# A decoder layer on one core: another order of the work up to the first FFN tile and on GpSimd

## The edit

- GpSimd takes the power of half 0 (`inverse_deviation_2(0)`) ahead of the six indirect stores, not behind them. It no longer scales z; in the FFN loop it adds the outputs at other points, the last three of them late.
- The transposes of x1 go to other PSUM banks (half 0 to 4 and 5, half 1 to 6 and 7), so they no longer wait for the copies of the cross-attention's probabilities out of banks 0 and 1; that wait moves to `mix`. The transposes of the gate and up weights now share banks 6 and 7.
- z divided by its scale (`z_values`) is made by VectorE, four operations a half. Before, GpSimd made six of the eight tiles and ScalarE two. The rounding of a half (`round_z`) goes in two parts, one tile and three tiles.
- ScalarE squares x1 by pairs of tiles, the first pair ahead of the second exponential; the squares of half 1's deviations come ahead of its transposes.
- VectorE does `weighted_values(1, (1, 2))` ahead of `add_cross`, `up_difference` behind `z_scales(0)`, and `add_projection(1, 1)` inside the first turn of the loop.
- At the end, the down product of the last tile but one has a bank of its own, and VectorE scales the product of the tile before it after the last rounding.

```diff
@@ -163,10 +163,12 @@
         bank = [es.enter_context(nc.psum_tensor(f"bank{i}", [P, 512], F32)) for i in range(8)]
         FFN_BANKS = [(0, 1), (2, 3)]
         QT_BANK, DOWN_BANK = 6, 7
+        LAST_DOWN_BANKS = {NT - 2: 3, NT - 1: 5}
         X1_BANKS = [(6, 7), (4, 5)]
         XM_BANKS = [(0, 1), (6, 7)]
         QX_BANKS = [(0, 1), (4, 5)]
-        DOWN_T_BANKS, WEIGHT_BANKS = (0, 1), [(2, 3), (6, 7)]
+        DOWN_T_BANKS, WEIGHT_BANKS = (0, 1), [(6, 7), (6, 7)]
+        X1T_BANKS = [(4, 5), (6, 7)]
         QKV_BANKS = [(0, 1, 2, 3), (2, 3, 4, 5)]


...
@@ -375,20 +377,11 @@
                         qwdT_file[0:n, t, :], None,
                     ).then_inc(qwdT_stored, 16)

-            def z_over_scale(h):
-                gp.wait_ge(z_inv_ready, h + 1)
-                gp.wait_ge(dev_ready, (h + 1) * SEQ)
-                gp.wait_ge(x1_out, 2 * h + 2)
-                for n in range(h * SEQ + (2 if h == 0 else 0), (h + 1) * SEQ):
-                    gp.tensor_scalar(z_val[:, n, :], dev_sb[:, n, :], z_inv[:, n:n + 1], 1.0,
-                                     ALU.mult, ALU.mult).then_inc(z_val_ready, 1)
-
             over_scale(0)
             context_probabilities()
             over_scale(1)
+            inverse_deviation_2(0)
             file_down_rows()
-            inverse_deviation_2(0)
-            z_over_scale(0)
             inverse_deviation_3(0)

             def scale_silu(n):
@@ -407,17 +400,20 @@

             gp.wait_ge(wsb_in, 48)
             scale_silu(0)
-            for n in range(NT + 1):
-                if n == 1:
-                    inverse_deviation_2(1)
-                if n + 1 < NT:
-                    scale_silu(n + 1)
-                if n == 1:
-                    z_over_scale(1)
-                if n == 2:
-                    inverse_deviation_3(1)
-                if 3 <= n:
-                    add_output(n - 3)
+            scale_silu(1)
+            inverse_deviation_2(1)
+            scale_silu(2)
+            scale_silu(3)
+            inverse_deviation_3(1)
+            for n in range(SEQ, NT):
+                scale_silu(n)
+                if n < NT - 1:
+                    add_output(n - SEQ)
+            gp.wait_ge(qt_ready, NT - 2)
+            add_output(NT - 5)
+            add_output(NT - 4)
+            gp.wait_ge(qt_ready, NT + 1)
+            add_output(NT - 3)


         @block.tensor
@@ -479,6 +475,7 @@
             def mix(h, u):

                 pe.wait_ge(x1T_out, 2 * h + u + 1)
+                pe.wait_ge(probsT_out, 3 + u)
                 for j in range(2):
                     s = 2 * u + j
                     n = h * SEQ + s
@@ -576,8 +573,10 @@
                 pe.wait_ge(qtT_out, n + 1)
                 if n == 0:
                     pe.wait_ge(qwdT_in, 32)
-                b = DOWN_BANK if n < NT - 1 else 5
-                if 1 <= n < NT - 1:
+                b = LAST_DOWN_BANKS.get(n, DOWN_BANK)
+                if n == NT - 2:
+                    pe.wait_ge(t_ready, 2 * NT)
+                elif 1 <= n < NT - 2:
                     pe.wait_ge(o1_ready, n)
                 for t in range(FT):
                     if n == NT - 1 and t == FT // 2:
@@ -686,31 +685,30 @@
             cross_T(2)
             cross_T(3)
             for u in range(2):
-                pe.wait_ge(probsT_out, 3 + u)
-                residual_T(0, (0, 1), u)
+                residual_T(0, X1T_BANKS[0], u)
             mix(0, 0)
             mix(0, 1)
             pe.wait_ge(w_row_out, 1)
+            pe.wait_ge(x1_out, 2)
             weights_T(0)
-            pe.wait_ge(x1_out, 2)
-            weights_T(1)
-            pe.wait_ge(qwT_out, 4)
             attention_T(1, (2, 3), 0)
             attention_T(1, (2, 3), 1)
             project(1, 0)
+            pe.wait_ge(qwT_out, 4)
+            weights_T(1)
             pe.wait_ge(x2_ready, 2)
             rounded_T(0, 0, QX_BANKS[0][0])
             rounded_T(0, 1, QX_BANKS[0][1])
             pe.wait_ge(attT_out, 4)
             gate(0)
             up(0)
+            gate(1)
             project(1, 1)
-            gate(1)
             pe.wait_ge(qwT_out, 6)
-            for u in range(2):
-                residual_T(1, (6, 7), u)
+            residual_T(1, X1T_BANKS[1], 0)
             gate(2)
             up(1)
+            residual_T(1, X1T_BANKS[1], 1)
             mix(1, 0)
             mix(1, 1)
             pe.wait_ge(x2_ready, 4)
...
@@ -769,11 +767,10 @@
                     act.activation(dev_sb[:, n, :], x2_sb[:, n, :], ACT.Identity, bias=row_sum[:, 1, n:n + 1],
                                    scale=-float(HID)).then_inc(dev_ready, 1)

-            def squares_of_x1(h):
-
-                for n in range(h * SEQ, (h + 1) * SEQ):
-                    if n % 2 == 0:
-                        act.wait_ge(x1_out, n // 2 + 1)
+            def squares_of_x1(h, u):
+
+                act.wait_ge(x1_out, 2 * h + u + 1)
+                for n in range(h * SEQ + 2 * u, h * SEQ + 2 * u + 2):
                     act.activation(squares[:, n, :], x1_sb[:, n, :], ACT.Square, bias=row_sum[:, 0, n:n + 1],
                                    scale=-float(HID), accum_out=row_var[:, 0, n:n + 1]).then_inc(var_ready[0], 1)

...
@@ -838,11 +834,8 @@
             def z_over_scale(h):
                 act.wait_ge(dev_ready, (h + 1) * SEQ)
                 act.wait_ge(z_inv_ready, h + 1)
-                act.wait_ge(x1_out, 2 * h + 2)
                 for n in range(h * SEQ, (h + 1) * SEQ):
                     magnitude(z_big[:, n, :], dev_sb[:, n, :], z_inv_big[:, n:n + 1]).then_inc(z_big_ready, 1)
-                    if n < 2:
-                        copy(z_val[:, n, :], dev_sb[:, n, :], scale=z_inv[:, n:n + 1]).then_inc(z_val0_ready, 1)

             def z_T(h, part, b):
                 act.wait_ge(qxT_ps, 2 * h + part + 1)
...
@@ -930,9 +924,10 @@
                     act.activation(xa_exp[:, i, :], bank[4 + s][:, t * 256:(t + 1) * 256], ACT.Exp,
                                    bias=negmax[:, i:i + 1], accum_out=xa_sum[:, i:i + 1]).then_inc(xexp_done, 1)
             attention_out(0, 1, 1)
-            over_scale(1)
-            for s in range(2, SEQ):
-                keys_values(1, s)
+            keys_values(1, 2)
+            over_scale(FT, FT + 2)
+            keys_values(1, 3)
+            over_scale(FT + 2, WT)
             down_weights_out(0)
             down_weights_out(1)
             act.wait_ge(w_row_ps, 1)
@@ -940,29 +935,33 @@
             cross_out(0)
             cross_out(1)
             cross_out(2)
+            squares_of_x1(0, 0)
+            pair_out(x1T, 0, 0, X1T_BANKS[0], x1T_ps, x1T_out)
             exp_scores(1)
             cross_out(3)
-            half_T(x1T, 0, (0, 1), x1T_ps, x1T_out)
-            squares_of_x1(0)
+            pair_out(x1T, 0, 1, X1T_BANKS[0], x1T_ps, x1T_out)
+            squares_of_x1(0, 1)
             act.activation(warm[:, :], ones[:, 0:1], ACT.Silu)
-            gate_up_weights(0)
             deviations(0)
             squares_of_deviations(0)
+            attention_out(1, 0, 2)
             z_over_scale(0)
-            attention_out(1, 0, 2)
+            attention_out(1, 1, 3)
+            gate_up_weights(0)
+            z_T(0, 0, QX_BANKS[0][0])
             gate_up_weights(1)
-            attention_out(1, 1, 3)
-            z_T(0, 0, QX_BANKS[0][0])
             z_T(0, 1, QX_BANKS[0][1])
             silu(0)
             silu(1)
-            half_T(x1T, 1, (6, 7), x1T_ps, x1T_out)
-            squares_of_x1(1)
+            for u in range(2):
+                pair_out(x1T, 1, u, X1T_BANKS[1], x1T_ps, x1T_out)
+                squares_of_x1(1, u)
             for n in range(NT + 1):
                 if n == 1:
                     deviations(1)
                 if n == 2:
                     z_over_scale(1)
+                    squares_of_deviations(1)
                 if n + 2 < NT and n in (1, 3, 4, 5):
                     silu(n + 2)
                 if n == NT - 1:
@@ -972,8 +971,6 @@
                     z_T(1, 1, QX_BANKS[1][1])
                 if n < NT - 1:
                     t_over_scale(n)
-                if n == 2:
-                    squares_of_deviations(1)
                 if n >= 1:
                     t_T(n - 1)
                 if n in (0, 2):
@@ -1142,14 +1139,20 @@
                 step(v.reciprocal(z_inv[:, sl], z_step[:, sl]))
                 v.tensor_scalar(z_inv_big[:, sl], z_inv[:, sl], SHIFT, None, ALU.mult).then_inc(z_inv_ready, 1)

+            def z_values(h):
+                dve.wait_ge(z_inv_ready, h + 1)
+                for n in range(h * SEQ, (h + 1) * SEQ):
+                    v.tensor_scalar(z_val[:, n, :], dev_sb[:, n, :], z_inv[:, n:n + 1], None, ALU.mult
+                                    ).then_inc(z_val_ready, 1)
+
             def round_z(h):
-                sl = slice(h * SEQ, (h + 1) * SEQ)
-                dve.wait_ge(z_big_ready, (h + 1) * SEQ)
-                big = z_big[:, sl, :]
```

(58 more changed lines are left out.)

## The program it belongs to

```python
def decoder(x, ctx):                                    # x: 4 x 256 x 256, float32
    x1 = x + attention(norm(x))                         # causal over the 4 positions, 16 heads, 4 key heads
    z = norm(x1)
    query, key = ctx @ Wq.T + bq, ctx @ Wk.T + bk       # ctx: 4 x 256 x 128
    x2 = x1 + z @ softmax(query @ key.T).T
    return x2 + ffn(norm(x2))

def ffn(z):                                             # 704 inner features
    qz, sz = fp8(z / row_scale(z)), row_scale(z)        # the scale is the row's largest magnitude / 448
    g, u = (qz * sz) @ q(w_gate).T, (qz * sz) @ q(w_up).T
    t = silu(g) * u
    qt, st = fp8(t / row_scale(t)), row_scale(t)
    return (qt * st) @ q(w_down).T                      # q(w): each row of w rounded with its own scale
```

## Baseline

| | before |
|---|---|
| median of 3 runs (lowest to highest) | 124.75 us (123.94 to 126.32) |
| profiled execution: own time / span | 124.2 us / 122.4 us |
| VectorE busy | 101.6 us (83%) |
| TensorE busy | 90.3 us (74%), mean granted clock 0.888 |
| ScalarE busy | 83.4 us (68%) |
| GpSimd busy | 62.3 us (51%) |
| six indirect stores of GpSimd | 7.3 us, 1221 ns each |
| GpSimd's scaling of z (L383) | 3.7 us, 626 ns each |

### Profiler output for the unedited kernel

How to read it: one execution, slowest core, us unless ns; L and a number is a source line. 1 busy time by engine, 2 the same in 40 slices (tenths; PEclk the granted TensorE clock), 3 DMA queues, 4 the chain that set the end, 5 groups by cost and what they waited for, 6 DMA issues and landing times.

```text
span 122.4 us, 1742 instructions
## 1 busy us (share of the span) xinstructions
PE 90.3 (74%) x509; PEld 66.6 (54%) x509; DVE 101.6 (83%) x205; ACT 83.4 (68%) x195; POOL 62.3 (51%) x97
## 2 busy tenths in 40 slices
PE   3857999979999949919999993252847566186980
PEld 3736666649969728719877682130424343144950
DVE  0468899999979999089574997989999999999962
ACT  3046878394899459957964699890595997747730
POOL 7067890019469988811905546068006977432300
PEclk9999999999999999995899999955586799955599
DMA  2999940000000046230000000000000011111012
GB/s 81 266 384 308 296 145 0 5 0 0 3 3 0 5 104 239 58 101 17 0 0 0 5 0 0 0 0 0 0 0 3 17 37 34 43 48 43 0 43 86
DMA packets 8403, 7.26 MB, mean 59 GB/s; under 512 B 1565, under 2 KB 7786, under 8 KB 8394
## 3 DMA queue, kind: packets, MB, share of 16 engines
q1 hardware_dynamic: 7466, 6.79, 18.3%
q0 software_dynamic: 192, 0.36, 0.9%
q10 hardware_dynamic: 736, 0.00, 0.3%
HBM read 5.74 MB, written 1.42 MB: 58 GB/s over the span
## 4 chain that ended last, share of the span: by engine, by line
PE 14%; ACT 13%; DVE 13%; issue 11%; POOL 4%; DVEq 0%; ACTq 0%; POOLq 0%
PE bank L585 3%; PE bank L475 3%; PE bank L463 2%; PE bank L593 2%; ACT area L861 2%; DVE area L1052 2%; ACT t_big L755 2%; ACT area L752 2%; PE bank L534 2%; DVE t_sb L1175 2%; ACT qtT L752 2%; POOL x_sb L383 2%; DVE x_sb L1151 2%; POOL area L401 1%; ACT squares L785 1%
## 5 line engine op out<-in xcount | busy, mean ns | idle before, releaser
L401 POOL TENSOR_TENSOR area<-area,wsb_gu 128x352 f32<-128x352 f32 x16 | 15.8, 1011 | 10.9 <-ACT area L861 7.6
L534 PE MATMUL bank<-qguT,qxT 128*128 128x352 bf16 x64 | 15.1, 375 | 2.0 <-DVE x_sb L1132 1.8
L585 PE MATMUL bank<-qwdT,qtT 128*128 128x256 bf16 x48 | 8.8, 334 | 9.4 <-ACT qtT L752 9.4
L463 PE MATMUL bank<-ident,area 128*128 128x128 f32 x80 | 11.3, 304 | 2.9 <-DVE area L1052 2.8
L463 PEld LDWEIGHTS bank<-ident,area 128*128 128x128 f32 x80 | 10.6, 214 | 3.6 <-DVE area L1052 3.3
L363 POOL TENSOR_SCALAR wgu_sb<-wgu_sb,w_inv 128x256 f32<-128x256 f32 x11 | 7.3, 679 | 8.7 <-ACT w_big L755 8.7
L585 PEld LDWEIGHTS bank<-qwdT,qtT 128*128 128x128 bf16 x48 | 4.8, 115 | 12.1 <-ACT qtT L752 11.1
L861 ACT ACTIVATE area<-area,z_scale 128x352 f32<-128x352 f32 x16 | 8.4, 580 | 4.2 <-DVE area L1163 2.8
L534 PEld LDWEIGHTS bank<-qguT,qxT 128*128 128x128 bf16 x64 | 6.9, 116 | 7.3 <-DVE x_sb L1132 2.2
L450 PE MATMUL bank<-wqkvT,z1T 128*128 128x384 f32 (+1 forms) x32 | 10.5, 483 | 0.0
L755 ACT ACTIVATE t_big<-t_sb,t_inv 128x704 bf16<-128x704 f32 x8 | 7.0, 879 | 4.4 <-DVE t_inv L1192 4.4
(11 more groups left out here) (134 smaller groups left out, 251.9 us busy)
## 6 DMA issues: line engine op xcount, KB each, us to landing
out_dram<-x_sb SPq DMA_DIRECT2D x8, 128.0 KB, 1.7
wd_sb<-in_L_ffn_w_down_dram SPq DMA_DIRECT2D x2, 352.0 KB, 5.5
wsb_gu<-scale_rows SPq DMA_DIRECT2D x2, 352.0 KB, 3.8
wgu_sb<-in_L_ffn_w_gate_dram SPq DMA_DIRECT2D x1, 640.0 KB, 7.9
wgu_sb<-in_L_ffn_w_up_dram SPq DMA_DIRECT2D x1, 640.0 KB, 6.0
x_sb<-in_x_dram SPq DMA_DIRECT2D x2, 256.0 KB, 3.8
x_sb<-in_x_dram SPq DMA_DIRECT2D x1, 512.0 KB, 6.7
ctx_sb<-in_ctx_dram SPq DMA_DIRECT2D x1, 512.0 KB, 8.2
```

Source lines behind the costliest of these rows:

```text
L401: gp.tensor_tensor(sg[:, n % 2, cols], sg[:, n % 2, cols], wsb_gu[:, 1, cols], ALU.mult).then_inc(sg_scaled, 1)
L463: last = pe.matmul(bank[banks[u]][:, (2 * c + j) * P:(2 * c + j + 1) * P], pv[:, h, first_pair[q] + k, c * P:(c + 1) * P], ident[:, :], st ...
L534: last = pe.matmul(bank[FFN_BANKS[k][a]][:, 0:FH], qxT[:, n, c, :], qguT[:, c, a, k * FH:(k + 1) * FH], start=(c == 0), stop=(c == KC - 1))
L585: last = pe.matmul(bank[b][:, 0:HID], qtT[:, n % 2, t, :], qwdT[:, t, :], start=(t == 0), stop=(t == FT - 1))
```

## Timing with the edit

The edit saved 4.1% of the run time.

The changed kernel takes 119.03 us (median of 4 runs, 118.7 to 120.07) against 124.47 us before (median of 4, 123.94 to 126.32). The ratio is 0.9591, with a 95% interval of 0.9505 to 0.9677: faster by 4.1%, some 5.1 to 5.4 us. The profiled execution took 118.7 us, its span is 116.9 us, against 122.4 us.

The account below looks back on a forecast made before the run. VectorE was taken to set the pace up to the first FFN tile and be nearly always busy from about 69 us. About 4 us there plus about 0.4 at the end made about 4.3 us: 120.4 us, range 118.0 to 123.2.

Parts of the forecast that it names:

- The strongest way to the other side: First tile's activations held back, half 1 on its old chain, z_values' 2.4 us unpaid: about 1 us lost, 125.8 us; slower 0.05.
- The sum to the first activations: Up to the first FFN tile: three waits less z_values and later weights, activations about 4 us earlier than 68.60.
- 3.48, 1.49 and 1.70 us of waits: VectorE's waits for GpSimd's power, ScalarE's scaled z and half 1's projection, in us; the change removes or fills them.
- 1.2 us for z_values: Estimated cost on VectorE of dividing z by its scale, about 1.2 us a half.
- 1.3 us for the later up weights: Up weights transposed later, in banks shared with gate weights, hold back the first up product: about 1.3 us.
- bound of 0.42 us for one operation: A 128x256 operation on VectorE takes at most 0.42 us; given beside the z_values estimate.
- z_values of half 1: In half 1, another 1.2 us on VectorE, got back by the rounding: 1.84 us beside busy GpSimd, 1.23 in half 0.
- 0.4 us for the end: At the kernel's end, about 0.4 us saved; separately, squares leaving the chain at 90.10 are worth a few tenths.

## Review

### Why the prediction was right, and where its sum was off

The prediction said that VectorE sets the pace up to the first FFN tile, that its waits there go, and that the time ends at 120.4 us (118.0 to 123.2). The kernel went from 124.47 to 119.03 us (ratio 0.9591, 0.9505 to 0.9677): the direction and the mechanism were right, the gain was 0.7 to 1.1 us larger than the 4.35 us that were forecast.

**The main cause** is GpSimd's order, together with the move of z off GpSimd. Before, the power of four numbers per row that add_cross needs stood behind six indirect stores; VectorE waited 3.48 us for it, to 52.58, though its input was there at 49.09. With the stores alone put back ahead of the power in the changed kernel, it took 124.45 us against 124.42 us of the kernel before: no gain is left, although z is on VectorE there. The power ahead of the stores as the only change to the kernel before gave 0.6% (123.73 us), because the two tiles of z that GpSimd scaled then came behind the stores and VectorE waited for them. With z of half 0 scaled by VectorE as well the gain was 2.1% (122.35 us), half of the whole. In the changed kernel, z of half 0 put back on GpSimd behind the stores cost 3.7 us (122.75 us): VectorE saved 1.26 us of work and waited 3.94 us. The strongest way to the other side that the prediction named was that the stores and the later up weights hold up the first tile. The stores did not: they end at 57.96, and VectorE waits for TensorE, not for GpSimd, ahead of the activations of tile 0. The up weights did, at the price that the prediction had put in its sum.

**What the rest adds.** The other half of the gain needs the rest of the change, which gives nothing while the stores stand ahead of the power (the 124.45 us above). The x1 banks are worth 1.3 us of it: with x1 of half 0 transposed into banks 0 and 1 again, behind the copies of the probabilities, the kernel took 120.4 us. What the remainder gives, ScalarE's squares by pairs, the weighted values ahead of add_cross, the moved projection sum, half 1 and the end of the loop, was not taken apart by runs.

**The sum to the first activations was too small.** The prediction added 3.48, 1.49 and 1.70 us of waits, took off 1.2 us for z_values and 1.3 us for the later up weights, and came to about 4 us. Measured: 6.31 us. The two costs were right in size: z_values took 1.19 us, and VectorE waits 1.29 us for the gate product of tile 1, which TensorE makes behind the up product of tile 0, when ScalarE has copied the up weights and, behind them, the rounded z. That they fit so well is partly luck. The prediction's bound of 0.42 us for one operation would give 1.7 us for z_values, and add_cross, of the same shape, takes 0.48 us; the 1.3 us for the weights was worked out from no row. Three gains were left out. All waits for ScalarE, TensorE and GpSimd between add_cross and the first activations add up to 7.60 us before (two of 0.52 and 0.41 us had been passed over) and 1.60 us after. VectorE reached this stretch 0.86 us earlier, since two waits went, 0.7 us for the exponentials and 0.2 us for the keys: `gate_difference` now comes ahead of the context sums, and ScalarE copies the keys ahead of its last magnitudes. And add_projection(1, 1), the second projection sum of half 1, left the path, 0.70 us. So 6.00 + 0.86 + 0.70 - 1.19, less 0.09 for the rounding in two parts, gives 6.28 of the 6.31 us.

**Half 1 gave 1.85 us of it back, where the prediction had nothing.** The lead fell to 5.05 us at add_cross of half 1: the projection sum moved in there (0.68 us) and VectorE waits 0.74 us for half 1's power, 0.24 us before; GpSimd in turn had stood idle for 2.85 us until ScalarE's squares were there. It fell to 4.46 us because the step of z, a multiplication of four numbers per row, took 0.76 us, 0.17 us before. It ran from 74.96 to 75.72, and a GpSimd multiplication ran from 73.88 to 75.70. In the timeline of all engines of the changed kernel, 74 to 83 us:

```profile
73.88 1.82 POOL L394 TENSOR_TENSOR area<-area,wsb_gu 128x352 f32<-128x352 f32 x2 [2.35 <-DVE qt L1210]
...
74.96 0.76 DVE L1138 TENSOR_SCALAR z_step<-z_max 128x4 f32<-128x4 f32 x1
```

The Trainium skill, "SBUF — State Buffer", section "Who interferes with whom", says that a `tensor_scalar` of VectorE in a two-port mode and GpSimd lock each other out of a shared pair of ports for a whole instruction. These two rows agree in that the short one ends with GpSimd's, 0.02 us behind it; in which mode it ran, no row shows.

**z_values of half 1 paid for itself,** as the prediction said. It took 1.05 us of VectorE; the rounding took 2.69 us in place of 3.70 us, and a wait of 0.27 us went. That is a gain of 0.2 us beside the forecast of nothing. GpSimd's multiplications of whole tiles no longer run beside the rounding; before, from 82.69 on, they did, in GpSimd's timeline:

```profile
82.53 2.79 POOL L401 TENSOR_TENSOR area<-area,wsb_gu 128x352 f32<-128x352 f32 x2
```

**The tail was under-sized, and for another reason.** From VectorE's maximum of tile 3 (lead 4.47 us) to the last output (5.50 us) 1.03 us were gained, where the prediction had 0.4 us for the end. The end itself, behind the maximum of tile 7, gave only 0.16 us (8.38 us before, 8.22 after). The other 0.87 us are in the turns of the loop up to there (19.80 us before, 18.93 after). Single operations of VectorE are stretched in both kernels there, a 0.22 us scale to 0.89 us before and to 0.68 us after, with a GpSimd instruction beside it each time. Before:

```profile
96.84 2.13 POOL L401 TENSOR_TENSOR area<-area,wsb_gu 128x352 f32<-128x352 f32 x2
...
98.09 0.89 DVE L1187 TENSOR_SCALAR t_scale<-fp_div,t_max 128x2 f32<-128x2 f32 x1
```

and after:

```profile
88.42 1.00 POOL L399 TENSOR_TENSOR x_sb<-o,x_sb 128x256 f32<-128x256 f32 x1
...
88.76 0.68 DVE L1190 TENSOR_SCALAR t_scale<-fp_div,t_max 128x2 f32<-128x2 f32 x1
```

All stretches together come to about 1.7 us in these turns before and 0.8 us after, which is the whole difference. Which part of the change made them fewer was not tried.

**TensorE's clock was not in the prediction at all.** Putting the stores back cost 5.4 us although add_cross moved by only 4.57 us: TensorE stood idle 4.81 us behind VectorE's wait, its granted clock fell to 0.50 of 2.4 GHz, and 22 transposes took 5.07 us. With 14 idle-filling matmuls the clock stayed at 1.00, the transposes took 2.72 us, and the kernel 123.46 us in place of 124.45: of the 4.1% that the stores' old place costs, 1.1% went through the clock and 3.0% did not. The Trainium skill, "TensorE: Matmul & The Clock Gate", section "What's actually happening", says that an idle TensorE runs at 1.2 GHz and a busy one at 2.4 GHz. The rows agree (0.50 and 1.00 of 2.4 GHz). In the kernel before the clock was 0.65 on average from 56 to 60 us; in the changed kernel it was 1.00 all the way from 40 to 72 us. Over the whole kernel the clock is no better for the change: it falls to 0.63 from 72 to 76 us and to 0.50 from 76 to 80 us, and its mean is 0.883 in the profiled execution, against 0.888 in that of the kernel before.

### What to carry to other kernels

When an engine that is idle for half of the span makes the busiest one wait, look at what stands ahead of the awaited instruction in its program: a short operation on the path goes ahead of long ones that are needed later, and whatever else the path needs from that engine has to leave it, or the wait only moves one instruction further. So weigh such parts together; here they gave 0.6% alone, 2.1% as a pair and 4.1% with the reordering that feeds them. For the sum, add up every wait of the busiest engine in the stretch, not only the three longest, and look at what the wait does to TensorE's clock.

### What the runs showed of the hardware that was not expected

- A wait of another engine can cost twice, once as the wait and once on TensorE behind it: after 4.81 us of idle time the granted clock was 0.50 and 22 transposes took 5.07 us; with matmuls in that time, and 1.69 us of it left idle, it was 1.00 and they took 2.72 us.
- A VectorE instruction on four numbers per row, 0.17 us as a rule, took 0.76 us beside a GpSimd multiplication. GpSimd is held up too: its operation on four numbers, 0.19 us before, took 0.99 us beside VectorE's weighted values when x1's banks were put back.
